# Gating each channel tile's sum one recurrence group earlier on VectorE, in a fused state-space mixer and expert layer

### What does this kernel compute?

```python
def step(state, inp):
    a, bu, c = inp                                   # per token
    state = a * state + bu                           # the recurrence, [channel, 16 states]
    y = jnp.einsum('ben,bn->be', state, c)           # sum over the 16 states
    return (state, y)
...
y = (scan_out + hidden * D[None, :, None]) * jax.nn.silu(gate)   # the gate
return jnp.einsum('bel,eh->blh', y, W_out)
...
x = x + _layernorm(mixer(_layernorm(x)))
x = x + _layernorm(experts(_layernorm(x)))
```

### What does the change do?

`gate_y` of the tile before is called behind the recurrences of group 0 of the next tile, where it was called behind those of group 1. Nothing else is changed; the same instructions run on the same data. `gate_y` of tile e waits for the sum of all eight groups of tile e.

```diff
                 for s in range(SLOTS):
                     e, g = divmod(s, NG)
                     scan(now, e, g)
-                    if g == 1:
+                    if g == 0:
                         if e > 0:
                             gate_y(now, e - 1)
                         elif done is not None:
                             gate_y(done, ET - 1)
                     if g not in POOL_GROUPS[e]:
                         c_product(now, e, g)
```

### What did one profiled run look like?

One profiled execution on the slowest core, in us unless ns is written; L12 is line 12 of the kernel. 1 busy time (PEld: TensorE's weight loads), 2 busy tenths in 40 slices (PEclk: granted clock), 3 DMA queues, 4 the chain that ended last, 5 costly groups with the idle time before them and its releaser, 6 DMA issues. The chain is left out here.

```text
span 3065.9 us, 27895 instructions
## 1 busy us (share of the span) xinstructions
PE 2702.7 (88%) x6880; PEld 1247.3 (41%) x6880; DVE 2175.9 (71%) x2766; ACT 1469.8 (48%) x2671; POOL 2166.7 (71%) x1142
## 2 busy tenths in 40 slices
PE   7488988988988898898889889987679998999998
PEld 3133333333333333333333333333236555666443
DVE  2389788988878898887889888799723331222666
ACT  3346655755655575566557556655321111221443
POOL 0499888988888898888889888899804443000774
PEclk9789999999999999999999999999878999999999
DMA  3422501031140113114111311300054232887542
GB/s 116 155 100 79 196 25 52 31 132 45 48 134 30 49 35 132 45 45 131 36 46 37 132 45 46 127 25 31 0 190 155 93 136 77 273 269 244 181 132 84
DMA packets 130504, 301.81 MB, mean 98 GB/s; under 512 B 22848, under 2 KB 23104, under 8 KB 125856
## 3 DMA queue, kind: packets, MB, share of 16 engines
q1 hardware_dynamic: 96928, 243.61, 23.9%
q0 software_dynamic: 25088, 39.59, 3.7%
q10 hardware_dynamic: 8320, 16.78, 1.5%
HBM read 243.05 MB, written 101.19 MB: 112 GB/s over the span
## 5 line engine op out<-in xcount | busy, mean ns | idle before, releaser
L453 POOL TENSOR_TENSOR h_buf<-dtu,b_bc 128x1024 f32<-128x1024 f32 x512 | 1196.2, 2359 | 12.4 <-POOL dtu L443 8.5
L814 PE MATMUL y_p<-h_buf,ident 128*128 128x512 f32 x2048 | 1013.4, 628 | 150.7 <-POOL h_buf L463 146.6
L639 ACT ACTIVATE a_p<-dts,par 128x512 f32<-128x512 f32 x1024 | 663.7, 681 | 628.7 <-DVE h_buf L971 482.6
L463 POOL TENSOR_TENSOR h_buf<-h_buf,c_bc 128x1024 f32<-128x1024 f32 x256 | 603.3, 2357 | 204.6 <-ACT state L621 115.2
L814 PEld LDWEIGHTS y_p<-h_buf,ident 128*128 128x128 f32 x2048 | 397.0, 200 | 697.8 <-issue 443.6
L960 DVE TENSOR_TENSOR_SCAN a_p<-a_p,state,h_buf 128x512 f32<-128x512 f32 x256 | 314.4, 1274 | 45.0 <-ACT a_p L639 36.8
L960 DVE TENSOR_TENSOR_SCAN h_buf<-a_p,state,h_buf 128x512 f32<-128x512 f32 x256 | 311.7, 1266 | 33.7 <-POOL h_buf L453 17.9
L960 DVE TENSOR_TENSOR_SCAN a_p<-a_p,h_buf 128x512 f32<-128x512 f32 x256 | 299.4, 1215 | 49.8 <-ACT a_p L639 43.6
L960 DVE TENSOR_TENSOR_SCAN h_buf<-a_p,h_buf 128x512 f32<-128x512 f32 x256 | 295.9, 1204 | 38.7 <-POOL h_buf L453 32.3
L971 DVE TENSOR_TENSOR h_buf<-a_p,c_bc 128x1024 f32<-128x1024 f32 x256 | 311.6, 1217 | 3.3
L754 PE MATMUL hid_p<-xnt,wp 128*128 128x512 f32 x512 | 253.3, 621 | 47.4 <-DVE edge L934 33.0
(11 more groups left out here) (165 smaller groups left out, 3146.9 us busy)
## 6 DMA issues: line engine op xcount, KB each, us to landing
b_bc<-bc_scratch SPq DMA_DIRECT2D x64, 512.0 KB, 7.1
c_bc<-bc_scratch SPq DMA_DIRECT2D x64, 512.0 KB, 6.9
we<-in_wexp SPq DMA_DIRECT2D x32, 1024.0 KB, 7.0
wp<-in_wpack SPq DMA_DIRECT2D x66, 256.0 KB, 2.7
wg<-in_wgate SPq DMA_DIRECT2D x64, 256.0 KB, 2.7
xe_scratch<-xft ACTq DMA_DIRECT2D x8, 2048.0 KB, 7.8
xe<-xe_scratch SPq DMA_DIRECT2D x32, 512.0 KB, 4.0
ye_scratch<-yo POOLq DMA_DIRECT2D x32, 512.0 KB, 7.4
```

Of the source, the lines that this page charges most:

```text
L453: nc.gpsimd.tensor_tensor(h_buf[:, g % RING], dtu[:, e % 2, :].unsqueeze(1).to_broadcast((P, GN, CH)), b_bc[:, g * GN:(g + 1) * GN, :], AL ...
L463: nc.gpsimd.tensor_tensor(h_buf[:, g % RING], h_buf[:, g % RING], c_bc[:, g * GN:(g + 1) * GN, :], ALU.mult).then_inc(g_cp, 1)
L639: nc.scalar.activation(bank_of(g, k), dts[:, e % 2, :], ACT.Exp, scale=a_neg[:, e, n:n + 1]).then_inc(a_exp, 1)
L814: mm = nc.tensor.matmul(y_p[:], ident[:], h_buf[:, g % RING, k, :], start=False, stop=(g == NG - 1 and k == GN - 1))
```

### How fast was the old version?

| what | value |
|---|---|
| time before, median of 3 runs | 3064.23 us (3060.97 to 3064.36) |
| profiled execution: its own time, its span | 3067.51 us, 3065.9 us |
| mixer in the span: first skip term, last gate (starts) | 96.7 us, 2217.1 us |
| PE busy | 2702.7 us (88%) |
| DVE busy | 2175.9 us (71%) |
| ACT busy | 1469.8 us (48%) |
| POOL busy | 2166.7 us (71%) |
| mean granted TensorE clock | 0.951 |

### What was predicted before the run?

The prediction took VectorE to pace the mixer between tile boundaries. Of a new VectorE stall of about 86 us (49 x 1.0 + 15 x 2.44), about 48 us would show, giving 3112 us, range 3070 to 3146 us.

### What happened to the run time?

The changed kernel is slower by 3.1%, and the time lies above the range of the prediction.

A forecast was written before the change was run, and what follows sets the result against it.

The forecast's parts named there:

- The direction: Whole kernel: predicted slower, with chances 0.83 slower by over 0.2%, 0.06 within 0.2%, 0.11 faster by over 0.2%.
- VectorE paces the mixer where the gate stands: Mixer between tile boundaries: VectorE's work follows with short gaps, while ScalarE and GpSimd mostly wait for it.
- The size of the new stall: VectorE at the moved gate: 49 boundaries x 1.0 us plus 15 x 2.44 us, about 86 us.
- the share of the stall that shows in the end: Mixer: a little over half of 86 us, about 48 us, as some later VectorE waits for ScalarE and GpSimd shrink.
- TensorE's earlier start is slack: TensorE's skip terms: 49 x 1.4 us sooner, about 69 us, mostly slack, as next matmuls wait for the delayed engine's products.
- The strongest way to the other side: Bank freed 1.4 us sooner, TensorE runs ahead, 61.1 us of waits go: some 40 us less, about 3024 us; faster 0.11.

### Why was the prediction wrong?

The main cause is shown: the gate now stands in VectorE's order at a place where the sum is usually not finished, and VectorE stops there, ahead of group 1's recurrences. Its waits for the sum went from 61.1 to 155.9 us, 94.8 us more, and the time from 3064.3 to 3159.63 us, 95.3 us more in the medians and 88.1 us more in the two profiled executions. With the wait alone moved ahead, and the gate left where it was, the kernel took 3154.0 us.

- **The direction, and that VectorE paces the mixer where the gate stands, held.** The predicted slowdown came, through the predicted wait. In the trace of the kernel before, the sum ended 1.81 us (median of 63 boundaries) after group 0's recurrences. The same figure after the change is 1.81 us: it was there to be read.
- **The size of the new stall held, in part by luck.** The prediction had about 86 us, 1.0 us at each of the 49 boundaries where TensorE waited for the gate and 2.44 us at 15 others; 94.8 us was measured. Taken boundary by boundary from the trace of the kernel before, the sum's end less the end of group 0's recurrences, where positive, adds up to 143.7 us; less the 57 us already waited at these gates that is 87 us. But it is made up otherwise. The 49 boundaries give 58 us, not 49 us: at 15 of them the sum ends before group 0's recurrences, where there is no stall, and the mean lead counts these as less than none. The others give 29 us, not 37 us, and there are 14 of them, as the mixer's last gate keeps its place. The two errors nearly cancel.
- **The step that failed is the share of the stall that shows in the end.** The prediction took a little over half, 48 us of 86, as an estimate, since later waits of VectorE for ScalarE and GpSimd would shrink. They hardly did: all its waits for ScalarE's decays went from 89.0 to 76.2 us, those for GpSimd's inputs rose from 57.8 to 63.9 us, together 6.7 us less where the prediction needed 38 us. These engines mostly wait for VectorE themselves, and so came later with it: ScalarE's wait for VectorE's products grew from 482.6 to 562.8 us, GpSimd's for VectorE's recurrences and for the state that ScalarE copies from them from 199.9 to 286.5 us. All of VectorE's idle time but the waits for the sum shrank by only about 12 us in the mixer. Against 94.8 us of new waiting, the profiled executions are 88.1 us apart, or 0.93 of it, in place of the predicted 0.56. With the share at 1 the prediction's own 86 us would have given about 3150 us, in place of 3112 us.
- **A share nearer to half came with another kind of delay, and not in the predicted way.** With 72.8 us of plain work added at the same place the kernel took 3111.82 us, 46 us more, or 0.64 of it. During plain work TensorE goes on and VectorE's later wait for the sum gets shorter (61.1 to 51.0 us). During a wait for the sum it is TensorE that is waited for, and nothing is saved at the gate. This is 10.1 of the about 28 us by which VectorE's idle time fell there; the rest lies mostly in several smaller waits, and not in the two that the prediction named (decays 89.0 to 92.0 us, GpSimd's inputs 57.8 to 54.0 us). Why the smaller waits gave up more than in the changed kernel is not settled.
- **That TensorE's earlier start is slack held.** TensorE waited 55.2 us less for the gate, and 42.4 us more for GpSimd's products (146.6 to 189.0 us). With the gate early at just the 14 boundaries where the sum is nearly ready, the ratio was 1.0006 (0.9995 to 1.0017). With the wait early and the gate at its old place TensorE waited 110 us more for the gate than in the changed kernel, and the time was no longer. Busy time does not show this: of the mixer's 2121 us before, TensorE was busy 1821.6 us, VectorE 1816.4 us and GpSimd 1862.7 us. The Trainium skill, Perfetto Trace Analysis, section Identifying the Most-Contended Engine, says that the busy share of matmuls is not a good measure of how close a kernel is to the roofline, the best that the peak rates allow. The traces agree this far: TensorE was busy 88% of the span before and 87% after with the same 6880 matmuls, though the second span is 88.1 us longer.
- **The slack holds for an earlier start only.** With the gate behind group 2 VectorE's waits for the sum fell to 23.7 us, but TensorE's projections came late (ScalarE waited 78.8 us for the step sizes, 1.2 us before, and 102.0 us for the next chunk's input projection, 39.1 us before), VectorE's waits for ScalarE's decays grew from 88.6 to 211.2 us, and the kernel took 3157.32 us.
- **The strongest way to the other side**, by which the PSUM bank, free earlier, lets TensorE run ahead so that the waits for the sum go, did not happen: those waits grew. TensorE's last sum is held by the matmuls of other chunks that stand ahead of it in its order. With half of the input projections and three of eight steps of the output projection left out, the same move of the gate cost 59.4 us (3007.1 to 3066.48 us) in place of 95.3 us, and the wait grew by 54.2 us in place of 94.8 us.

### What carries over to other kernels?

On an engine that works in order, an instruction that waits for another engine belongs behind the work that covers that wait: list, for each occurrence, when the awaited result is ready against the end of the work before the new place, and add up the positive differences. On the engine that sets the pace count a new wait of this kind nearly in full (here 88.1 of 94.8 us), unless the trace shows a later wait that does not itself hang on that engine. And look at the other end too: here the place is right to within one group, since one earlier cost 95 us by the wait for the sum, and one later 91 us by what TensorE, and through it ScalarE, then got late.

### What did the runs show of the hardware?

The granted TensorE clock was 0.951 before, 0.938 with the gate behind group 0 and 0.926 with it behind group 2. A sum's matmul takes 592 ns in the median at the upper of the two levels and 1061 ns at the lower, 1.2 GHz; 92 of 2048 ran wholly at the lower level before and 143 after, and the mean went from 628 to 639 ns. This did not carry the loss: in the median the sum came as long after group 0's recurrences as before, 1.81 us, and the delays, where positive, add up to 146.1 us in place of 143.7 us. Nor does the clock order the times: with 72.8 us of plain work added it was 0.941 at 3111.82 us, and with matmuls left out and the gate in its old place 0.922 at 3007.1 us.

On VectorE an instruction can start a little before the one ahead of it has ended, and a wait takes that overlap away. Before the change 43 of 63 gates started before the recurrences ahead of them had ended, after it 14. Over the mixer VectorE's 1980 instructions overlapped by 105.5 us before and 100.0 us after; with 1.5 us of longer instructions that is the 6.9 us by which its busy time rose for the same work.
